# Down groups under the last quantising, and the last two head groups in one pass with the output projection

## The diff under test

- All of SBUF's large buffers of the two last stages are placed in 18 units of 8 KB per partition (`_units`), so that a region of `uW` that `_up` has released can hold something of `_attention` while `_up` still runs.
- 14 of the 64 down groups run inside `_up`, after its last Hadamard group: their weights and quantised values are loaded by the SP queue, TensorE runs ten of them ahead of `turn_max(3)` and four behind `spread_scale(3)`, and ScalarE's Tanh and VectorE's gate are put between the pieces of the last chunk's quantising. Attention's first keys, values and queries are loaded there too. The order of the down groups is that of `DOWN`.
- In `_attention` the other 50 down groups are dealt into steps 3 to 141. The tiles of the last two head groups run as one pass, eight heads for each block of queries, and the 64 groups of the output projection run beside them from step 149 on, half a group (8 matmuls) in each step. The output weights are loaded in eight pieces as down weights are released.
- There are 4 row buffers in place of 6 (two of them are the down stage's `aob`), 3 gate buffers in place of 4 and 5 of `PT` in place of 6; the values follow 5 steps behind in place of 6.

```diff
+        dm, th, oe, hbd = (sem("d_" + n) for n in ("mm", "th", "ev", "hb"))
+        dl, kl, ost = ([sem(f"d_{n}{i}") for i in range(2)] for n in ("wl", "kl", "os"))
+        units = _units(nc, st)
         _up(nc, sem, dve, locals())
...
+DOWN = ([(i, eh) for i in range(16) for eh in (0, 1)] + [(i, eh) for i in range(12) for eh in (2, 3)]
+        + [(i, 2) for i in range(12, 16)] + [(i, 3) for i in range(12, 16)])
+LOAD = [sum(DOWN[j][0] != DOWN[j - 1][0] for j in range(1, n + 1)) for n in range(64)]
+SLICE = [next(DOWN[n][0] for n in range(64) if LOAD[n] == v) for v in range(LOAD[-1] + 1)]
+LAST = [max(n for n in range(64) if LOAD[n] == v) for v in range(LOAD[-1] + 1)]
+NTD = 14
+
+
+def _units(nc, st):
+    place = {}
+
+    def layer(stack, name, plan):
+        for q in range(18):
+            used = 0
+            for part, shape, ty, size in plan.get(q, ()):
+                place[part] = stack.enter_context(nc.sbuf_tensor(part, [128] + shape, ty))
+                used += size
+            if used < 8192:
+                stack.enter_context(nc.sbuf_tensor(f"{name}{q}", [128, (8192 - used) // 2], BF16))
+
+    dn = lambda n: [(n, [16, 512], W8, 8192)]
+    wo = lambda n: [(n, [8, 512], BF16, 8192)]
+    kk = lambda n: [(n, [2, T], BF16, 8192)]
+    vv = lambda n: [(n, [16, 130], BF16, 4160)]
+    four = lambda n: (n, [4, 128], BF16, 1024)
+    row = lambda n: (n, [512], F32, 2048)
+    slab = lambda n: (n, [16, 128], BF16, 4096)
+    with ExitStack() as first:
+        layer(first, "padw", {q: [(f"uW{q}", [4, 512], F32, 8192)] for q in range(18)})
+    with ExitStack() as second:
+        layer(second, "pada", {
+            2: dn("dn00"), 16: dn("dn01"), 8: dn("dn10"), 3: dn("dn11"),
+            0: dn("dn20"), 1: dn("dn21"), 4: dn("dn30"), 5: dn("dn31"),
+            6: kk("kg0"), 11: kk("kg1"), 17: [("qb0", [4096], BF16, 8192)], 7: [("qb1", [4096], BF16, 8192)],
+            12: vv("vg0") + [four("att0"), four("att1"), four("attS0"), ("rrow", [128], F32, 512)],
+            13: vv("vg1") + [four("attS1"), ("sqb", [4, 128], F32, 2048)],
+            9: [("aK20", [32, 128], BF16, 8192)], 10: [("aK21", [32, 128], BF16, 8192)],
+            14: [slab("PT0"), slab("PT1")], 15: [slab("PT2"), slab("PT3")]})
+    layer(st, "padc", {
+        2: wo("wo00"), 16: wo("wo01"), 9: wo("wo10"), 10: wo("wo11"),
+        0: wo("wo20"), 1: wo("wo21"), 4: wo("wo30"), 5: wo("wo31"),
+        8: kk("kgX"), 3: vv("vgX") + [row("ogt2")],
+        11: [slab("attO0"), slab("attO1")], 13: [row("ogt0"), row("ogt1")]})
+    return place
...
-        return min(128, max(0, n - 1) * 128 // 122)
+        return min(128, max(0, n - 1) * 128 // 116)
...
+                for eh in range(2):
+                    for y in range(2):
+                        e.wait_ge(qd, 17 + 2 * eh + y)
+                        r = 32 + 8 * eh + 4 * y
+                        e.dma_start(out=un[f"dn{eh}{y}"][:, :, :].rearrange("p (r k) c -> p r (k c)", r=4),
+                                    in_=w8[r:r + 4, :, :].rearrange("r p c -> p r c")).then_inc(dl[eh], 16)
+
+                def values_in(v):
+                    if v < 2:
+                        e.wait_ge(xf, 11) if v == 0 else e.wait_ge(mm, 4 * NG)
+                    else:
+                        e.wait_ge(dm, LAST[v - 2] + 1)
+                    e.dma_start(out=xk[:, 4096 * (v % 2):4096 * (v % 2 + 1)],
+                                in_=K2_h[SLICE[v], :, :, :].rearrange("p k t -> p (k t)")).then_inc(kl[v % 2], 16)
+
+                def store_down(k):
+                    i, eh = DOWN[k]
+                    e.wait_ge(oe, k + 1)
+                    e.dma_start(out=g["o_h"][i * 128:(i + 1) * 128, eh * 512:(eh + 1) * 512],
+                                in_=ob[k % 2][:, :]).then_inc(ost[k % 2], 16)
+
+                for i in range(2):
+                    e.wait_ge(kst[i], 16 * 8)
+                values_in(0)
+                values_in(1)
+                e.wait_ge(qd, 24)
+                e.dma_start(out=un["kg0"][:, :, :], in_=g["kT_h"][:, 0:2 * T].rearrange(
+                    "p (c t) -> p c t", c=2)).then_inc(pre, 16)
+                e.dma_start(out=un["vg0"][:, :, 0:128], in_=g["v_h"][:, 0:T].rearrange(
+                    "p (k d) -> p k d", k=16)).then_inc(pre, 16)
+                for i in range(2):
+                    e.dma_start(out=un[f"qb{i}"][:, :].rearrange("p (c t) -> p c t", c=8),
+                                in_=g["qT_h"][:, 0:8 * T].rearrange("p (c t) -> p c t", c=8)[
+                                    :, :, 512 * i:512 * (i + 1)]).then_inc(pre, 16)
+                for k in range(NTD):
+                    store_down(k)
+                    if k % 2 and k // 2 + 2 < NTD // 2:
+                        values_in(k // 2 + 2)
+                e.wait_ge(pre, 64)
+                for i in range(2):
+                    e.wait_ge(ost[i], 16 * (NTD // 2))
...
+                def down(n):
+                    i, eh = DOWN[n]
+                    v = LOAD[n]
+                    if eh == 0:
+                        e.wait_ge(kl[v % 2], 16 * (v // 2 + 1))
+                    if n < 2:
+                        e.wait_ge(dl[eh], 32)
+                        e.wait_ge(rl, 4 * NG)
+                    else:
+                        e.wait_ge(oe, n - 1)
+                    for k in range(32):
+                        o = 4096 * (v % 2) + 128 * k
+                        op = e.matmul(psU[n % 2][:, :], xk[:, o:o + 128],
+                                      un[f"dn{eh}{k // 16}"][:, k % 16, :], start=(k == 0), stop=(k == 31))
+                    op.then_inc(dm, 1)
+
                 hadamard(4 * NG - 1)
+                for n in range(10):
+                    down(n)
...
                 turn_max(3)
                 spread_scale(3)
+                for n in range(10, NTD):
+                    down(n)
...
                 leave(2 * NG - 1)
-                for m in range(18, 24):
+                for m in range(18, 21):
                     convert(m)
+                squash(0)
+                for m in range(21, 24):
+                    convert(m)
+                for k in range(1, 6):
+                    squash(k)
                 for x in range(16):
                     magnitude(3, x)
+                    if x in (3, 9, 15):
+                        squash(6 + x // 6)
+                squash(9)
                 for m in range(24, 32):
                     convert(m)
+                    if m in (24, 26, 29, 31):
+                        squash((24, 26, 29, 31).index(m) + 10)
...
-                outer(3, 5, 12)
-                largest(3, 0, 16)
+                def gate(k):
+                    e.wait_ge(th, k + 1)
+                    e.scalar_tensor_tensor(ob[k % 2][:, :], ob[k % 2][:, :], 1.0, psU[k % 2][:, :],
+                                           AO.add, AO.mult).then_inc(oe, 1)
+
+                dve(e, e.tensor_tensor(hb[:, 0:12], g["m1c"][:, 0:12], g["m1c"][:, 0:12], AO.mult))
+                dve(e, e.tensor_tensor(hb[:, 0:12], hb[:, 0:12], g["m2c"][:, 0:12], AO.mult))
+                e.wait_ge(wrp, 2)
+                e.tensor_scalar(hb[:, 0:12], hb[:, 0:12], g["combo_s"][:, :], 0.5,
+                                AO.mult, AO.mult).then_inc(hbd, 1)
+                gate(0)
+                for k in range(5, 12):
+                    outer(3, k, k + 1)
+                    if k in (5, 6, 8, 9, 11):
+                        gate((1, 2, 0, 3, 4, 0, 5)[k - 5])
+                largest(3, 0, 3)
+                gate(6)
+                largest(3, 3, 9)
+                gate(7)
+                largest(3, 9, 15)
+                gate(8)
+                largest(3, 15, 16)
                 fold(3)
                 scale(3)
-                quantise(3, 0, 8)
+                gate(9)
+                for r in range(8):
+                    quantise(3, r, r + 1)
+                    if r in (0, 3, 6):
+                        gate(10 + r // 3)
+                gate(13)
...
-    NT, NM, SK, SV = 256, 64, 2, 6
-    D0, D1, O0 = 6, 176, 209
+    x, out, un, hb = g["x"], g["out"], g["units"], g["hb"]
+    NT, NM, SK, SV = 256, 64, 2, 5
+    D0, D1, O0 = 3, 142, 149
...
-        tiles = [(4 * gr + hh, qt) for gr in range(4) for qt in range(16) for hh in range(4)]
+        tiles = ([(4 * gr + hh, qt) for gr in range(2) for qt in range(16) for hh in range(4)]
+                 + [(8 + hh, qt) for qt in range(16) for hh in range(8)])
...
+            cum.append(cum[-1] + (max(240, 155 + 42 * (qt + 1)) - 28 * (qt + 1) if D0 <= s < D1 else 0))
+        y0 = 32 * NTD
+        dealt = [y0 + c * (2048 - y0) // cum[NT] for c in cum]
...
+                def out_weights(ch, y, used):
+                    e.wait_ge(dm, used)
+                    e.dma_start(out=un[f"wo{ch}{y}"][:, :, :],
...
                     if 16 <= s < 240 and 2 <= s % 16 < 6:
                         queries(s // 16 + 1, s % 16 - 2)
-                    if s < 192 and 16 <= s % 64 < 32 and s % 4 == 0:
```

(87 more changed lines are left out.)

227 lines of the change are left out of this document (112 added, 115 removed).

## What the kernel has to compute

```python
# one layer: x = x + s * g, per batch row of 2048 x 2048 (8 rows)
xn = _layernorm(x, axis=-1)
s = _L0_attn_ref(xn, ...)
g = _silu(_L0_ffn_ref(xn, L0_ffn_w_up, L0_ffn_w_down))
x = x + s * g

# attention: H = 16 heads, KVH = 4, D = 128, two maps (a = 0, 1)
q = rope((x @ Wq).reshape(b, s, H, 2 * D)); k = rope((x @ Wk)...); v = x @ Wv
energy = jnp.einsum('bqhad,bkhad->bahqk', qd, kd)          # causal
scores = jax.nn.softmax(energy / np.sqrt(D), axis=-1)
diff = scores[:, 0] - lam * scores[:, 1]
diff = jax.nn.softmax(jnp.where(causal, NEG, diff), axis=-1)
att = jnp.einsum('bhqv,bvhd->bqhd', diff, v)
att = att * rsqrt(mean(att * att) + EPS) * rms_w * (1 - LAM_INIT)
return att.reshape(b, s, E) @ Wo

# feed-forward: inner size 4096
def hbitlinear(x, w, bits):
    xq = act_quant(fwht(x), bits)      # per token: scale by the largest, round
    wq = weight_quant(w)               # ternary, one scale
    return jnp.einsum('bsh,oh->bso', xq, wq)
h = jnp.square(jax.nn.relu(hbitlinear(hidden_states, w_up, 8)))
out = hbitlinear(h, w_down, 8)
```

## Where the time went without the edit

| | us |
|---|---|
| time, median of 3 runs | 3054.08 (3049.82 to 3072.0) |
| the profiled execution | 3072.01 |
| its span (slowest core) | 3070.5 |
| PE busy | 2576.1 (84%) |
| DVE busy | 1923.8 (63%) |
| ACT busy | 1786.9 (58%) |
| POOL busy | 708.7 (23%) |

### Its profile

One profiled execution on the slowest core, in us unless ns is written; L12 is line 12 of the kernel. 1 busy time (PEld: TensorE's weight loads), 2 busy tenths in 40 slices (PEclk: granted clock), 3 DMA queues, 4 the chain that ended last, 5 costly groups with the idle time before them and its releaser, 6 DMA issues. The chain is left out here.

```text
span 3070.5 us, 46723 instructions; the slowest of 8 cores (3009.7 to 3070.5 us)
## 1 busy us (share of the span) xinstructions
PE 2576.1 (84%) x13263; PEld 1246.3 (41%) x13504; DVE 1923.8 (63%) x3049; ACT 1786.9 (58%) x3051; POOL 708.7 (23%) x1189
## 2 busy tenths in 40 slices
PE   4899899999997997888871299999999965686787
PEld 2444444444443443333330045554555533343343
DVE  4488387777762276685969566556556654663563
ACT  5532254444434655665563479977997987454670
POOL 0000000000001221121210243244225422442343
PEclk9999999999998998999985599999999987798899
DMA  5457698887824553634521586679577779799998
GB/s 168 125 193 240 191 284 230 230 231 217 241 62 134 141 164 95 191 109 149 153 80 56 172 200 147 135 146 160 129 148 162 146 148 154 144 187 137 168 204 207
DMA packets 467325, 504.76 MB, mean 164 GB/s; under 512 B 340721, under 2 KB 373874, under 8 KB 450178
## 3 DMA queue, kind: packets, MB, share of 16 engines
q1 hardware_dynamic: 392338, 243.69, 36.0%
q0 software_dynamic: 74736, 258.07, 32.7%
HBM read 348.55 MB, written 104.86 MB: 148 GB/s over the span
## 5 line engine op out<-in xcount | busy, mean ns | idle before, releaser
L1394 ACT ACTIVATE eb<-psE 128x1024 bf16<-128x1024 f32 (+7 forms) x768 | 589.1, 773 | 240.4 <-PE psE L1312 160.5
L592 PE MATMUL psP<-xn,pw 128*128 128x512 bf16 x2509 | 552.9, 381 | 9.7 <-PEq L237 7.0
L1341 PE MATMUL psD<-adnw,aK 128*128 128x512 fp8e4 x2048 | 530.2, 383 | 0.0
L812 PE MATMUL psU<-uxq,upw 128*128 128x512 bf16 x2002 | 478.0, 390 | 13.6 <-DMA uxq<-xq_h 10.9
L1308 PE MATMUL psE<-kg,qb 128*128 128x512 bf16 (+3 forms) x1199 | 362.4, 364 | 92.6 <-ACT eb L1394 52.9
L592 PEld LDWEIGHTS psP<-xn,pw 128*128 128x128 bf16 x2560 | 250.9, 98 | 311.2 <-issue 10.9
L1403 ACT ACTIVATE P<-eb,R 128x128 bf16<-128x128 bf16 (+15 forms) x256 | 305.1, 1192 | 63.0 <-DMA PT<-P 46.6
L812 PEld LDWEIGHTS psU<-uxq,upw 128*128 128x128 fp8e4 x2048 | 205.3, 100 | 313.9 <-issue 114.4
L1360 PE MATMUL psD<-wos,attO 128*128 128x512 bf16 x990 | 256.7, 395 | 81.4 <-DVE ogt L1488 50.3
L1325 PE MATMUL psA<-vg,PT 128*128 128x129 bf16 x2176 | 259.9, 229 | 53.0 <-DMA PT<-P 44.1
L616 ACT COPY Xs<-psP 64x512 f32<-64x512 f32 x160 | 93.1, 582 | 284.0 <-DVE qkst L650 199.4
(11 more groups left out here) (155 smaller groups left out, 3910.9 us busy)
## 6 DMA issues: line engine op xcount, KB each, us to landing
wst<-wffn POOLq DMA_DIRECT2D x32, 1024.0 KB, 7.0
w<-wffn SPq DMA_DIRECT2D x32, 1024.0 KB, 8.2
wsm<-wffn SPq DMA_DIRECT2D x32, 1024.0 KB, 8.1
upw<-w_h SPq DMA_DIRECT2D x128, 256.0 KB, 3.4
uw<-wffn POOLq DMA_DIRECT2D x128, 256.0 KB, 3.6
pw<-wkq POOLq DMA_DIRECT2D x20, 1024.0 KB, 15.4
xt<-x SPq DMA_DIRECT2D x16, 1024.0 KB, 4.9
qT_h<-qkst POOLq DMA_DIRECT2D x32, 512.0 KB, 4.2
```

Of the source, the lines that this page charges most:

```text
L592: op = e.matmul(psP[n % NP][:, :], wst[u % 3][:, ec, (i // 4) * 128:(i // 4 + 1) * 128], xn[:, ec, (i % 4) * 512:(i % 4 + 1) * 512], start ...
L812: op = e.matmul(psU[n % 3][:, :], upw[n % 4][:, f, :], xq[:, f, :], start=(f == 0), stop=(f == 15))
L1341: op = e.matmul(psD[n % 2][:, :], K2[i % 2][:, k, :], dnw[:, eh, k, :], start=(k == 0), stop=(k == 31))
L1394: e.activation(eb[c][t % (4 - c)][:, b * 128:(b + nb) * 128], psE[c][:, 0:nb * 128], AF.Exp, scale=ISQ, accum_out=Za[:, a:a + 1]).then_inc ...
```

## A guess before measuring

The prediction took TensorE to bound attention from 1800 to 2500 us, busy 676 of 700 us. From 3054 us it subtracted 89 us for down matmuls and 45 us at the end, giving 2920 us, range 2840 to 3000.

## On the chip

New time over old: 0.9848, so faster.

The changed kernel is 1.5% faster: its time is 0.9848 of that before, 95% interval 0.9801 to 0.9895, so about 3008 us against the 3054.08 us of before. The prediction was 2920 us, range 2840 to 3000. The profiled execution took 3024.12 us on its slowest core; the page of that core has

The account below looks back on a forecast made before the run.

Parts of the forecast that it names:

- the start: Up stage's end: gates and waits may add 20 us, against 15 to 20 us of loads hidden; attention starts about when before.
- the groups' worth in attention: Attention, 1800 to 2500 us, bound by TensorE: 448 fewer down matmuls at 0.20 us each give back 89 us.
- the end: After 2480 us: fewer waits for row stores and output weights' loads standing apart, counted as 45 us saved.
- The quicker clock: Attention's start, where TensorE ran at half clock before: filling the hole gives a quicker clock; no time stated for it.
- leaves little more: ScalarE, busy 607 us of 1800 to 2500 us, doesn't stop the 89 us saving but leaves little beyond it.
- The stores' waits: After 2480 us: GpSimd's 166 us of waits should shrink, as 64 output groups over 128 tiles give stores two attention steps.
- the small tiles would be bound by the stores: Last pass: with only 4 row buffers left, its small tiles are shorter than a store; no separate size given.
- the output weights' loads would stand apart: Near the end: a transpose of P took 41 us beside these loads; spaced apart, they help save part of 45 us.
- The way in which it could have become slower: Last pass: store waits hold the masks, 64 stores at 3.5 us more, 224 us, ending about 3145 us; slower's chance 0.04.

## Afterwards

### Why the prediction was wrong

It had the direction right and the size three times too large: 134 us forecast, 46 us measured (1.5%, interval 0.9801 to 0.9895 of the time before). The main cause of the outcome: the 14 down groups made attention 60 us shorter, but made it start 47 us later, so they brought 13 us, and some 30 us came from the rest of the change. With every down group left in attention and all else changed, attention starts 10 us earlier than before and is 21 us shorter (1294.7 to 1273.3 us); then the 14 groups move its start 47 us later and make it 60 us shorter (1273.3 to 1213.1 us). That makes -44 of the -46 us (first energies and spans, medians over cores). Of the 88 us between forecast and result, the start has 37, the groups' worth in attention 29, and the end 24 (90 in all, by these medians). Inside the last lies a loss of some 30 us: the last eight down groups each loaded a slice of their own.

- **The start was forecast as unchanged: this step failed.** Some 20 us of gates and waits were to be paid for by 15 to 20 us of loads that go under the quantising. The loads brought 10 us (with no early groups, attention starts at 1739.6 us against 1749.6). The groups cost 43 us, from the last Hadamard matmul to the first energies 148.5 against 105.2 us (the other 4 of the 47 us lie ahead of that matmul, where the kernels tried differ by up to 6 us). Of that, 24 us come with the first six groups (the last chunk's largest values are folded 97.7 us behind the last Hadamard matmul with six groups and 74.1 with none), and 18.5 us with the last four, 16 of them behind the fold. The first 24 us are mostly waits between in-order programs: on one core VectorE waited 12.5 us for a Tanh that stood behind a conversion and 5.2 us for a conversion, and the gates' own work took 4 us (6 x 0.69), 22 us together; ahead of this TensorE had waited 13 us for the first slice.

  Two runs each moved one link: with the Tanh put ahead of the conversion the stretch lost 4 to 6 us, and with attention's loads put later nothing clear of the spread between kernels (146.8 us, the same up stage elsewhere 146.0 to 148.6), though the stores that had stood beside these loads then landed in 3.2 to 3.7 us in place of 13.0. So no single one of the links tried is the cause; which would have to go for the rest is left open. The quicker clock that was forecast did come, but small: in attention's first 20 us the granted clock on core 0 was 0.67 in place of 0.50.

- **A group in attention was priced by TensorE's share: mis-sized.** TensorE was busy for 97% of the stretch, so 14 groups were to give back 89 us, 6.4 us each; they gave 60, 4.3 each. A part of the miss is in the price itself: it divided TensorE's time over three groups of matmuls and left out the mask's, busy for 70.7 us in the same stretch; with them it would have been 82 us. The rest is seen by tiles. In the large, undisturbed tiles 48 to 63, two groups fewer gave 9.9 us (103.0 to 93.1), 4.9 each, while TensorE's busy share fell from 100% to 96% and ScalarE's rose from 87% to 93%. With the head groups left one after the other, 1.9 groups fewer gave 5.4 us in the same tiles, 2.9 each, and ScalarE rose from 92% to 97%. So ScalarE is the next bound in the large tiles. In the small tiles 64 to 79, beside large loads, it is busy for 48% of the time; there 59% of the chain of work that ended last, on one core, are transposes on their way. There what was gained is lost again: with the early groups and without the merged pass, the down stretch lost 89 us of TensorE's busy time (707 to 618 us) and none of its length (736.9 and 738.4 us). The forecast had that row, and read it as "leaves little more", without putting it into the sum. The Trainium skill, "Perfetto Trace Analysis", section "Identifying the Most-Contended Engine", warns that matmul busy share is a poor measure of how near TensorE is to its peak, and asks for the kernel's share of the peak matmul rate and the busy share of the weight loads instead. The trace agrees: weight loads were busy for 359 of 700 us where matmuls had 676.

- **The new order of the down groups was not priced at all.** Sixteen slices were loaded once each before; now four column blocks go in two rounds, and the last eight groups have a 1 MB load for each. With these eight in pairs, and one block of output weights loaded later, the kernel ran at 0.9713 (0.968 to 0.9746) of the time before in place of 0.9848; the down stretch fell from 646.6 to 611.7 us, and 11 us of this came back behind it. TensorE's share of that stretch (95% before, 88% after) hints at it: in pairs it is 91% (561 of 614 us).

- **The end, forecast as 45 us better, was 21 us better,** and its mechanism was in part another. The stores' waits fell as forecast, 57 us in place of 166, but not because the output groups were spread over twice as many tiles: with the head groups one after the other and a whole output group in each step they were 64 us. Which other part of the change did it is not shown. That the small tiles would be bound by the stores did not come true to any length; from about 2650 to 2950 us ScalarE was the bound, with 46 to 50 us busy in every 50. That the output weights' loads would stand apart was right and less worth than thought: their cost moves with them. At the change of head group, where the first of them stand, sixteen small tiles took 59.3 us; with these loads put beside large tiles, the small ones had 51.4 us and the large ones 90.5 in place of 77.8 us. The 21 us also hold the loss by single slices, which the kernel with no early group had too, so without it the rest of the change would be worth more; that was not run.

- **The way in which it could have become slower,** 3.5 us more at each of 64 stores, did not occur: GpSimd's 23 waits for stores were 57 us together, the longest 8.2 us.

### What to carry to other kernels

Before moving work into another engine's hole, follow the first and the last piece of it through every in-order program it touches: what it waits for when it arrives, what stands ahead of its closing operation, and what must land before the stage may end. Six groups cost as much at the start as ten did (128.7 and 130.0 us from the last Hadamard matmul to the first energies, 105.2 with none). Price a move out of a "97% busy" stretch by the next engine's share as well, and count the loads that a new order of the work adds: here they were worth 1.4% of the kernel, nearly as much as the whole change. And take the parts of a change one by one before crediting one of them: more of this gain came without the moved groups than with them.

### What the runs showed of the hardware

- A store of 0.5 MB on SyncE's queue that landed in 2.9 us took 17.0 us beside six 1 MB loads on GpSimd's queue, and 13.0 us beside 3.5 MB of such loads. With the 3.5 MB moved away, the stores at that place landed in 3.2 to 3.7 us.
- Loads of output weights (each 2 MB read, 1 MB written) took 20.4 us in the median. The longest transpose of P beside them (tiles 64 to 79, median over cores) took 21.7 us, and 15.0 us with the loads moved away; in tiles 96 to 111, where they were moved to, it took 23.3 us in place of 8.6. Moving them left their cost, or raised it (8 us saved, 13 us lost).
- TensorE's granted clock stood at 0.50 from 1640 to 1660 us with no matmul before, and at 0.77 with 16 of 20 us busy after; in the last stretch it rose from 0.85 to 0.95 with TensorE's share from 71% to 77%. What this was worth by itself was not measured.
